# A two-block transformer kernel on one core: attention bodies rewritten in halves of four head pairs on 32- and 64-wide tiles

### What is the reference?

```python
# DIM=128, DEPTH=6, HEADS=16, DIM_HEAD=64, WINDOW=32, INNER=1024
def attn_layer(x, Wqkv, qs, ksc, Wo):
    q, k, v = split(x @ Wqkv)                      # 16 heads of 64
    q = l2norm(q) * qs ;  k = l2norm(k) * ksc      # norm over the 64 of a head
    q = q * cos * scale + rotate_half(q) * sin * scale
    k = k * cos / scale + rotate_half(k) * sin / scale
    # a query sees its own window of 32 keys (causal) and the window before (at most 32 back)
    sim = where(mask, -max, einsum('bhwie,bhwje->bhwij', bq, bk2) * 8.0)
    return einsum('bhwij,bhwje->bhwie', softmax(sim), bv2) @ Wo

def ffn_layer(x, g, bln, W1, b1, W2, b2):          # 128 -> 2 x 341 -> 128
    a, gate = split((layernorm(x) * g + bln) @ W1 + b1)
    return a * gelu(gate, approximate=False) @ W2 + b2

for i in range(DEPTH):
    x = attn_layer(shift_tokens(x), ...) + x       # shift: upper 64 features one token later
    x = ffn_layer(shift_tokens(x), ...) + x
```

### What was edited?

The eight steps of a body become two halves of four head pairs each.

- q and k of a pair are squared, multiplied by the tables (whose scales are folded in once per layer by GpSimd) and added as one tile of 2 x 512 columns. The rotated halves are no longer divided by their norm one by one: squares are kept in fp32 and reduced to 32 rows with a 128 x 32 matrix, four of them side by side in one PSUM bank; ScalarE takes the inverse root of that bank once; eight rows of it are written to memory and read back spread over 64 partitions each (1 MB written to SBUF per half of a half), and VectorE scales two pairs with one instruction.
- Scores are formed per window: 32 queries by 64 keys for the maxima (bf16, read from the fp32 tile with a stride of two), 32 keys by 64 queries for the probabilities (fp32), each on a 32-column block of the array and a 64-row half of it. Mask and maxima are added by one matmul with a selection matrix.
- Attention is one matmul per window, pair and head on 32 rows and 64 columns. Sums of probabilities come from eight matmuls with a 128 x 32 matrix, are inverted in one instruction, go out to memory and come back spread; GpSimd multiplies them in.
- Values are computed in fp32 per window of 32 tokens, one 32-column block per pair, and evicted by ScalarE alone.
- The shifted input is made by DMA and split by GpSimd. The feed-forward layer of a sequence is spread over the two following bodies.
- The programs of ScalarE, VectorE, GpSimd and SyncE are written out for all bodies; TensorE loops over pairs of bodies.

```diff
-            def max_scores(n, p, h):
-                for b in range(2):
-                    dst = bank[2 + 2 * h + b]
-                    pe.matmul(dst[:, 0:2 * KEYS], eye16, local_mask[:, b * KEYS:(b + 2) * KEYS], start=True, stop=False)
-                    for c in range(2 * b, 2 * b + 2):
-                        mm = pe.matmul(dst[:, (c % 2) * KEYS:(c % 2 + 1) * KEYS], q16[rows, p % 2, c * P:(c + 1) * P],
-                                       k16[rows, p % 2, c * P:c * P + KEYS], start=False, stop=(c % 2 == 1))
+            def norm2(n, c):
+                pe.wait_ge(s_sq, 4 * n + 2 * c + 2)
...
+                for t in range(4):
+                    mm = pe.matmul(N_BANK[SLOT * t:SLOT * (t + 1), :], in_head, sq[:, t // 2, t % 2, :],
+                                   start=True, stop=True)
+            def value_tile(g, a, par, t):
...
+                for j in range(4):
+                    for pair in range(GROUP):
+                        at = WINDOW * (4 * t + j)
+                        mm = pe.matmul(N_BANK[SLOT * pair:SLOT * (pair + 1), j * P:(j + 1) * P],
+                                       x_shift[:, par, at:at + WINDOW], wv_sb[:, 4 * a + pair, :], start=True, stop=True)
+            def max_scores(n, a):
+                pe.wait_ge(s_fin, 2 * n + 2)
+                for u in range(2):
+                    if some(n):
+                        pe.wait_ge(s_oe, 2 * n - 1 + u)
+                    dst = ring[1 + u]
+                    for h in range(2):
+                        pe.matmul(dst[:, h, :], eye16, query_mask.unsqueeze(1).to_broadcast([P, 2, 2 * P]),
+                                  start=True, stop=False, skip_group_check=True)
+                    for pair in range(2):
+                        for i in range(CHUNKS):
+                            for c in range(4):
+                                for h in range(2):
+                                    rows = slice(DIM_HEAD * h, DIM_HEAD * (h + 1))
+                                    w = 4 * i + c
+                                    skip = WINDOW if w == 0 else 0
+                                    at = pair * 2 * P + i * 2 * WINDOW
+                                    q0, k0 = 2 * WINDOW * w + 1, 2 * WINDOW * (w - 1) + 1 + 2 * skip
+                                    mm = pe.matmul(dst[SLOT * c:SLOT * (c + 1), h, at + skip:at + 2 * WINDOW],
+                                                   rot16[rows, a, 2 * u + pair, 0, q0:q0 + 2 * WINDOW - 1:2],
+                                                   rot16[rows, a, 2 * u + pair, 1, k0:k0 + 2 * (2 * WINDOW - skip) - 1:2],
+                                                   start=False, stop=(pair == 1 and i == CHUNKS - 1), skip_group_check=True)
+            def turned_scores(n, a):
+                pe.wait_ge(s_nm, n + 1)
+                for e in range(2):
+                    dst = ring[1 + e]
+                    for h in range(2):
+                        pe.matmul(dst[:, h, :], pick[e][h], key_rows[0:MAX_ROWS + 8, :], start=True, stop=False,
+                                  skip_group_check=True)
+                    for j in range(e, BLOCKS, 2):
+                        at, wide_ = WINDOW * j, queries(j, e)      # 64 queries, 32 for the last block
+                        for pair in range(GROUP):
+                            for h in range(2):
+                                rows = slice(DIM_HEAD * h, DIM_HEAD * (h + 1))
+                                mm = pe.matmul(dst[SLOT * pair:SLOT * (pair + 1), h, at:at + wide_],
+                                               rot[rows, a, pair, 1, at:at + WINDOW], rot[rows, a, pair, 0, at:at + wide_],
+                                               start=False, stop=(j + 2 >= BLOCKS), skip_group_check=True)
+            def sum_probs(n, last):
...
+                for e in range(2):
+                    for t in range(4):
+                        q = (t % 2) * TOK // 2
+                        mm = pe.matmul(N_BANK[SLOT * t:SLOT * (t + 1), 0:TOK // 2], in_pair,
+                                       probs[:, e, t // 2, q:q + TOK // 2], start=(e == 0), stop=(e == 1))
+            def attend_local(n, a):
...
+                                mm = pe.matmul(bank[2 + pair][DIM_HEAD * h:DIM_HEAD * (h + 1), at:at + wide_],
+                                               v_sb[keys, a, col:col + DIM_HEAD], probs[keys, e, h, at:at + wide_],
+                                               start=(e == 0 and j == 0), stop=(e == 1 and j == BLOCKS - 1),
+                                               skip_group_check=True)
# TensorE, one half (a = 0 or 1); mine and late are the feed-forward parts of the two bodies before
+                        project(gn, an, parn, 0)
+                        late.get("g2", nothing)()
+                        value_tile(gn, an, parn, 0)
+                        mine.get("mean", nothing)()
+                        project(gn, an, parn, 1)
+                        late.get("v0", nothing)()
+                    max_scores(n, a)
+                        value_tile(gn, an, parn, 1)
+                        late.get("v1", nothing)()
+                        norm2(n + 1, 0)
+                        project(gn, an, parn, 2)
+                    turn_max(n, end)
...
+                        value_tile(gn, an, parn, 2)
+                    turned_scores(n, a)
...
+                        project(gn, an, parn, 3)
+                        mine.get("wo0", nothing)()
+                        value_tile(gn, an, parn, 3)
+                        norm2(n + 1, 1)
+                    sum_probs(n, end)
+                    attend_local(n, a)
# ScalarE
+            def rnorm(c):
+                act.wait_ge(s_n2, c + 1)
+                act.activation(r_norm[:], N_BANK[:], ACT.Ln, bias=const(C_TINY), scale=float(2 ** NORM_SHIFT)
+                act.activation(r_norm[:], r_norm[:], ACT.Exp, bias=const(C_SHIFT), scale=-0.5).then_inc(s_r, 1)
# SyncE
+            def store_norms(c, k):
+                sp.dma_start(r_rows[k, :, :], r_norm[0:P:SLOT // 2, :]).then_inc(s_rd, 16)
+            def spread_norms(c, k):
+                    sp.dma_start(r_all[DIM_HEAD * h:DIM_HEAD * (h + 1), :, :],
+                                 r_rows[k, h:8:2, :].partition_broadcast(DIM_HEAD)).then_inc(s_rb, 16)
# VectorE
+            def rope(g, a, i):
+                dve.tensor_tensor(sin_raw[:].rearrange("p a t -> p (a t)"), both,
+                                  tab_sb[:, bass.ds(at + 2 * TOK, 2 * TOK)], ALU.mult).then_inc(s_sin, 1)
+                dve.tensor_tensor(rot[:, a, i, :, :].rearrange("p a t -> p (a t)"), both,
+                                  tab_sb[:, bass.ds(at, 2 * TOK)], ALU.mult).then_inc(s_cos, 1)
+            def final(n, a, c):
+                dve.wait_ge(s_rb, 32 * (2 * n + c + 1))
+                dve.wait_ge(s_rot, 4 * n + 2 * c + 2)
+                dst = rot[:, a, 2 * c:2 * c + 2, :, :].rearrange("p g i t -> p (g i) t")
+                dve.scalar_tensor_tensor(out=dst, in0=r_all[:], scalar=NORM_CAP, in1=dst, op0=ALU.min, op1=ALU.mult
```

More of the change, by code:

```diff
@@ L229, in build_program @@
+        blocks_flat = v_sb[:, 1, 0:3 * GROUP * P // 2].bitcast(BF16)
+        blocks_sb = blocks_flat.rearrange("p (a b c) -> p a b c", a=3, b=GROUP)
+        eye_rows, causal_rows, causal_turned_rows = (blocks_sb[:, i, :, :] for i in range(3))
         s_const = sem("const_loaded")
@@ L354, in ring_pair, with some, queries @@
             return ring[PLACE[phase, g, i] % 3]
[L356 to L364, removed]
+        F_BANK, N_BANK = bank[6], bank[7]
+        HALF = D // 2
+        def some(value):
+            return not (isinstance(value, int) and value <= 0)
+        def queries(j, e):
+            return min(2 * WINDOW, TOK - WINDOW * j)
         block = ctx.enter_context(nc.Block())
@@ L437, in _, with layer @@
+            def layer(l, par, first=False, last=False):
+                for s in range(SEQS):
+                    body(l, s, par, first, last)
+            load_tables(0, 0)
+            load_values(0, 0)
+            load_values(0, 1)
             for pair in range(PAIRS):
@@ L530, in split_w1 @@
                 pool.wait_ge(p_w1, l + 1)
[L531 to L544 removed]
+                pool.tensor_tensor(w1_lo[:], raw, w1_hi[:].bitcast(F32), ALU.subtract).then_inc(s_w1s, 1)
@@ L934, in _ @@
-            attend_local(PAIRS * BODIES - 1, BODIES - 1, PAIRS - 1, 1)
-            tail = ffn_parts(BODIES - 1, False)
-            for key in sorted(tail):
-                tail[key]()
+            body(0, 0, new=False, old=False)
+            body(1, 1, old=False)
+            with pe.Fori(0, BODIES // 2 - 2) as i:
+                body(2 * i + 2, 0)
+                body(2 * i + 3, 1)
+            body(BODIES - 2, 0)
+            body(BODIES - 1, 1, last=True)
+            late, mine = ffn_parts(BODIES - 2), ffn_parts(BODIES - 1)
@@ L1140, in _ @@
+            squares(0, 0)
+            value_out(0, 0, 0)
+            squares(0, 1)
```

(19 more changed lines are left out.)

1118 lines of the change are left out of this document (597 added, 521 removed).

### What does the profiler show before the change?

The page is one execution under the profiler, slowest core; times in us unless marked ns, Lnnn a source line. Parts: engine busy times, 40 slices in busy tenths (PEclk is TensorE's granted clock), DMA queues, the critical chain, the costliest instruction groups (busy, mean ns, idle before and its releaser), DMA issues.

```text
span 3380.3 us, 58863 instructions
## 1 busy us (share of the span) xinstructions
PE 3232.9 (96%) x19248; PEld 2090.5 (62%) x19248; DVE 2205.7 (65%) x3629; ACT 2309.6 (68%) x3969; POOL 1247.1 (37%) x1137
## 2 busy tenths in 40 slices
PE   5999899999999999999999999999999999999996
PEld 2444566666666666666666666666666666666663
DVE  4444567667667677666766766766766766766763
ACT  2445567777767777766777766777776777776772
POOL 4222333336333345333344333354432354433320
PEclk9688899999999999999999999999998999999997
DMA  3000000111101011110111100111100111100100
GB/s 83 1 2 2 32 35 35 37 38 49 43 35 39 33 40 51 37 39 31 37 43 45 42 35 31 37 48 40 46 33 29 37 48 43 44 29 34 37 32 19
DMA packets 101798, 122.72 MB, mean 36 GB/s; under 512 B 21988, under 2 KB 50786, under 8 KB 101602
## 3 DMA queue, kind: packets, MB, share of 16 engines
q1 hardware_dynamic: 101730, 121.81, 10.3%
HBM read 20.04 MB, written 1.05 MB: 6 GB/s over the span
## 4 chain that ended last, share of the span: by engine, by line
PE 85%; ACT 6%; DVE 4%; issue 3%; POOL 1%; DMA 1%; SPq 0%; DVEq 0%; ACTq 0%; POOLq 0%
PE ring L822 15%; PE ring L844 12%; PE ring L800 5%; PE bank L861 5%; PE ring L820 5%; PE ring L798 4%; PE ring L830 4%; PE ring L810 3%; PE bank L584 3%; PE ring L584 3%; PE bank L768 2%; PE ring L768 2%; PE ring L585 2%; PE ring L586 2%; PE bank L586 2%
## 5 line engine op out<-in xcount | busy, mean ns | idle before, releaser
L514 POOL TENSOR_TENSOR sq_lo<-sq_q,sq_hi 128x512 fp32r<-128x512 f32 x192 | 244.6, 1274 | 1182.3 <-ACT sq_hi L1041 1182.2
L822 PE MATMUL ring<-fin 64*128 64x160 f32 (+1 forms) x3072 | 608.8, 319 | 0.0
L1334 DVE TENSOR_REDUCE neg_max<-ring 128x2 bf16<-128x320 f32 x768 | 357.3, 488 | 275.3 <-PE ring L800 271.0
L844 PEld LDWEIGHTS ring<-probs_t,v_sb 128*128 128x128 f32 x3072 | 469.3, 199 | 72.6 <-issue 33.8
L822 PEld LDWEIGHTS ring<-fin 64*128 64x128 f32 x3072 | 441.5, 188 | 109.9 <-issue 5.5
L844 PE MATMUL ring<-probs_t,v_sb 128*128 128x160 f32 (+1 forms) x3072 | 506.9, 311 | 0.7 <-ACT probs_t L1065 0.7
L1056 ACT ACTIVATE neg_row<-ring 1x512 bf16<-1x512 f32 x384 | 225.1, 586 | 276.2 <-PE ring L810 271.7
L1065 ACT ACTIVATE probs_t<-ring 128x320 f32<-128x320 f32 (+1 forms) x768 | 284.1, 422 | 184.6 <-PE ring L830 184.6
L523 POOL TENSOR_TENSOR rot_k<-tc_k,ts_k 128x512 f32<-128x512 f32 x192 | 258.6, 1347 | 368.3 <-issue 368.2
L1344 DVE TENSOR_TENSOR o_feat<-ring,inv_sums 64x512 f32<-64x512 f32 x384 | 263.5, 686 | 170.8 <-ACT inv_sums L1077 167.9
L523 POOL TENSOR_TENSOR rot_q<-tc_q,ts_q 128x512 f32<-128x512 f32 x192 | 245.3, 1278 | 280.6 <-DMA ts_q<-sr_q 259.2
(11 more groups left out here) (188 smaller groups left out, 6145.2 us busy)
## 6 DMA issues: line engine op xcount, KB each, us to landing
ts_q<-sr_q SPq DMA_DIRECT2D x384, 128.0 KB, 2.0
ts_k<-sr_k SPq DMA_DIRECT2D x384, 128.0 KB, 2.0
w_raw<-in_L_ffn_Wqkv SPq DMA_DIRECT2D x48, 192.0 KB, 2.8
wo_sb<-in_L_ffn_Wo SPq DMA_DIRECT2D x6, 512.0 KB, 4.0
w_raw<-in_L_ffn_W SPq DMA_DIRECT2D x6, 341.0 KB, 3.0
rot_sb<-in_rotary SPq DMA_DIRECT2D x1, 1024.0 KB
out<-x_tok SPq DMA_DIRECT2D x16, 64.0 KB, 1.6
state<-in_blocks SPq DMA_DIRECT2D x1, 768.0 KB
```

The lines of the kernel that those rows point to most:

```text
L514: pool.tensor_tensor(sq_lo[:, i, :], sq[i][:], sq_hi[:, i, :].bitcast(F32), ALU.subtract).then_inc(s_sql[i], 1)
L822: pe.matmul(dst[:, at:at + q], k_fin[rows, p % 2, c * P:(c + 1) * P], q_fin[rows, p % 2, c * P:c * P + q], start=False, stop=False)
L844: mm = pe.matmul(dst[:, c * P:c * P + q], v_sb[:, c, p, h * DIM_HEAD:h * DIM_HEAD + P], probs_t[:, h, c * KEYS:c * KEYS + q], start=(c == ...
L1334: dve.tensor_reduce(neg_max[:, h, 2 * b:2 * b + 2], bank[2 + 2 * h + b][:, 0:2 * KEYS].rearrange("p (c k) -> p c k", c=2), AX_X, ALU.max, ...
```

### How fast was the old version?

| | before |
|---|---|
| median of 3 executions (lowest to highest) | 3387.65 us (3383.19 to 3399.04) |
| the profiled execution's span | 3380.3 us |
| TensorE matmul busy | 3232.9 us (96%), 19248 passes |
| TensorE weight load busy | 2090.5 us (62%) |
| VectorE busy | 2205.7 us (65%), 3629 instructions |
| ScalarE busy | 2309.6 us (68%), 3969 |
| GpSimd busy | 1247.1 us (37%), 1137 |
| DMA, share of 16 engines; bytes | 10.3%; 121.8 MB |
| chain that ended last | PE 85%, ACT 6%, DVE 4%, issue 3% |

### What did the forecast say?

TensorE was taken to bound the layer stage: 89 us of its work plus 8 us of waits per body, over 24 bodies, plus 390 us for global attention and tail, gave 2,720 us, range 2,420 to 3,120.

### Faster or slower?

The edit saved 13.3% of the run time.

| | before | after |
|---|---|---|
| median | 3393.18 us (4 runs, 3383.19 to 3399.04) | 2938.18 us (4 runs, 2925.83 to 2951.41) |
| profiled span | 3380.3 us | 2929.2 us |
| TensorE passes, busy | 19248, 3232.9 us (96%) | 44564, 2058.2 us (70%) |
| VectorE busy, instructions | 2205.7 us, 3629 | 1225.9 us, 1200 |
| ScalarE busy, instructions | 2309.6 us, 3969 | 1031.2 us, 1377 |

The ratio after to before is 0.8666, 95% interval 0.8613 to 0.872: the kernel is faster by 13.3%. Some executions run in a slower state, at a lower granted clock; the ratios leave them out.

The account below looks back on a forecast made before the run.

Parts of the forecast that it names:

- 384 short passes at 0.045 us, 17 us a half: Scores twice and attention on TensorE: 384 passes of 64 columns per half body, estimated at 0.045 us each, 17 us.
- Values: Value passes on TensorE: 128 per half body at 0.06 us each, 7.7 us.
- norms: Norms and sums on TensorE: 16 passes at 0.19 us plus 16 at 0.10 us, 4.6 us per half body.
- 8 us of waits, at full clock: Each body: 8 us added for the shared PSUM pair, the shared bank and scales going through memory before the scores.
- the strongest way to slower: short passes do not overlap: Short passes cost 0.10 us each at clock 0.82, adding 42 us a body, about 3,750 us; chance of slower 0.10.

### Why was the prediction right, and where its terms were not?

The forecast was 2,720 us, in a range of 2,420 to 3,120, and 0.88 for faster. The kernel measured 2,938 us against 3,393 before, a ratio of 0.8666 (0.8613 to 0.872). The direction and the range held.

**The main cause.** TensorE was the limit at 98% busy in the layer stage, and the change gives it passes that lie on different row and column blocks of its array and run at once. With the very same passes ordered so that neighbours fall on the same block, the kernel took 3,958 us, 1,020 more; a pass of the attention then took 79 ns instead of 13, one of the scores by key 50 instead of 13, one of the values 80 instead of 36. Counted at full clock (busy time on the lower clock level taken half, an estimate), TensorE's work in a body is 119 us before, 62.5 after and 110 in the order by block, so overlap makes 48 of the 56 us saved. Without it the change would have been a loss of 18%. The Trainium skill, TensorEngine Tiling (Array Packing), section Key Properties, says that different tiles can load weights and multiply in parallel; these runs agree.

**The step "384 short passes at 0.045 us, 17 us a half" was wrong twice.** A half has 640 of them (128 rounded scores, 256 scores by key, 256 attention), since a sequence has 16 blocks of 32 keys and an fp32 matmul is two passes. And each takes about 0.012 us: bursts of 128 are 1.48 us long. Together 7.4 us instead of 17. Values (1.08 us for 32 passes, 0.034 each instead of 0.06) and norms (1.06 us for 8 passes, 0.13 instead of 0.19) were also cheaper. Put together at full clock from the timeline, a half is 5.5 (projections) + 4.3 (values) + 2.1 (norms) + 1.1 (sums) + 7.4 + 2.4 (masks, turn) = 23 us, not 37, and a body with its feed-forward layer 61 us, not 89 (the trace gives 62.5 by the count above).

**The step "8 us of waits, at full clock" was far too small.** A body measured 105 us: TensorE busy for 73 of them and idle for 32. The 73 against 61 or 62.5 are the clock: over the layer stage the granted clock was 0.86 and TensorE spent 30% of the time on the lower of its two levels (1.2 GHz), against 7% before. In the last 3 us before a drop TensorE had been idle for 75% of the time, against 30% over the whole stage. But the share of idle time does not set the share of the lower level: with the passes ordered by block TensorE was busy for 90% of the layer stage and on the lower level for 34%. Of the 32 us idle (the parts overlap a little, since some stops for instructions are also waits for an engine):

- about 16 us (148 us per ms) are stops that end 1.0 to 2.2 us, mostly about 1.5 us, after a 16 KB packet of instructions has landed. The kernel before has none. The rate is high because each short pass is two instructions (a load of weights and a matmul), 3,600 a body, and bursts use up 256 of them in 1.5 us. Spreading the norms and the inverse sums with a quarter of their columns took the stops to 115 us per ms and the time to 2,832 us; one matmul in place of 16 per value tile took the stops to 132 and the time to 2,882; these two and the reordering of the next point together took it to 2,611, which is 103 us more than the three gains add up to, roughly half of that by a higher clock.
- 8 us were TensorE standing in its order before the mean of the feed-forward norm, whose input VectorE makes late, and 4 us before the feed-forward products. Moving the mean and the first gate product later in TensorE's order took the wait before the mean from 76 to 5 us per ms, and the time to 2,877 us only: the stops for instructions rose to 188 us per ms, and the wait for VectorE's table product from 15 to 37.
- 5 us were waits for the one PSUM bank that values, norms, maxima and sums share, and under 2 us for the PSUM pair of the projections. These two the forecast had named; the stops for instructions and the waits for the feed-forward inputs it had not.

So the total came within 8% by luck, through two errors of opposite sign: arithmetic 28 us a body too dear, clock and waits 36 us a body too cheap (12 + 32 against 8). The 8 us a body that remain are some 200 of the 218 us by which the forecast was low.

**The step "the strongest way to slower: short passes do not overlap" named the right condition.** The price given for it was 3,750 us, 42 us a body more, and the run that made it true took 3,958, 43 us a body more. That match is luck too: TensorE's work grew by 48 us a body at full clock, in more passes than the forecast counted and the values among them, the lower clock took 12 more, and 17 us of idle time went away. What was wrong is that the row taken as its evidence (0.10 us for a pass of 32 columns in the global attention) belongs to weights of 128 columns, where the passes of the change have 32 or 64; these took 0.05 to 0.08 us on a shared block.

**Written-out programs.** ScalarE and VectorE in loops again: 2,938 us, ratio 0.8762 (0.8674 to 0.885), no difference clear of the intervals. TensorE written out as well: 2,925, ratio 0.8647 (0.8587 to 0.8708), no difference that the intervals allow to claim.

**Left open.** Why the next packet of instructions is not there sooner: in the stop of 5.3 us its transfer began 2.6 us after TensorE had stopped, 9.5 us after the one before it had landed. With less data traffic the stops fell from 148 to 115 us per ms, with fewer instructions to 132, where two executions of the same kernel gave 148 and 153; how the queues share the DMA engines is not shown. What the lower clock costs by itself is estimated only, from 73 and 62.5 us: 11 us a body, some 260 in all. Six extra matmuls a half, put where TensorE waits, did not raise the clock (0.847), and cost 84 us.

### What carries over to other kernels?

Small matmuls were cheap here when neighbours in program order lay on different blocks of the array, and two to six times dearer when they did not: loop over the block in the innermost loops, and test the order by itself. Once passes take 13 ns, count TensorE's instructions and the bytes of the instruction queue, since their supply was a large part of the idle time here, and the profile shows it as idle that nothing released. Removing one wait can give back only part of it: here 7% of waiting was worth 2% at most, but three edits together were worth half as much again as their sum.

### What did the runs show that I had not expected?

- TensorE stopped for want of instructions in the middle of bursts: 12 to 15% of the layer stage, by how the stops are counted. The Trainium skill, Runtime: NRT & Kernel Launch, section Instruction fetch mechanics, describes a small buffer filled in 16 KiB blocks of 256 instructions; the trace agrees in the size of the packets. It calls the cost mostly hidden; here it is not, and the measurement decides.
- Some instructions of VectorE from SBUF to SBUF took several times as long beside a busy GpSimd. The first instruction that makes y_parts (the split input of the feed-forward products) took 486 ns in the kernel before, 2,466 after and 494 with the products by the inverse sums moved from GpSimd to VectorE; the second took 1,641, 2,715 and 750. The Trainium skill, SBUF — State Buffer, section SBUF: two separate sides, says that one of the two engines holds a shared pair of ports for a whole instruction and the other waits; the trace agrees: an instruction begun at 1507.61 us, while GpSimd multiplied from 1504.64 to 1509.79, ended at 1510.07. It was on the path, 22.6 us per ms of TensorE's waits, but without it the kernel did not get faster: other waits took its place.
- 128 fp32 passes of 64 columns, each with its own weights, took 1.48 us, 11.6 ns each.
- Extra matmuls in a stretch where TensorE waits cost 84 us and left the clock where it was.
